# One PSUM bank moved between two rings: three banks for scores, four for maxima

### Which function is being tuned?

```python
def _lepe_attn(q, k, v, cw, cbias, H_sp, W_sp):
    ...
    qw = to_win(q) * scale
    kw = to_win(k)
    ...
    lepe = jax.lax.conv_general_dilated(vwin, cw, (1, 1), 'SAME', feature_group_count=cb)
    ...
    attn = jax.nn.softmax(jnp.einsum('whnd,whmd->whnm', qw, kw), axis=-1)
    o = jnp.einsum('whnm,whmd->whnd', attn, vw) + lepe
```

### What does the change do?

Banks 0 to 2 now form ScalarE's ring and banks 3 to 6 VectorE's; bank 7 still holds the output sum. The starting values of the two semaphores that count emptied banks follow the sizes of the rings; that of `d_cb`, which has its place in the experts, stays at 3.

```diff
-A_BANKS, V_BANKS = 4, 3
+A_BANKS, V_BANKS = 3, 4
...
-                    3: [a_nm, d_sc],
-                    A_BANKS: [s_ae]}
+                    3: [a_nm, d_sc, s_ae]}
...
-                    4: [a_xn],
-                    V_BANKS: [s_ve, d_cb]}
+                    4: [a_xn, s_ve],
+                    3: [d_cb]}
```

### What did one profiled run look like?

The page is one execution under the profiler, slowest core; times in us unless marked ns, Lnnn a source line. Parts: engine busy times, 40 slices in busy tenths (PEclk is TensorE's granted clock), DMA queues, the critical chain, the costliest instruction groups (busy, mean ns, idle before and its releaser), DMA issues. The chain is left out here.

```text
span 6013.9 us, 112536 instructions
## 1 busy us (share of the span) xinstructions
PE 5506.1 (92%) x31662; PEld 2061.3 (34%) x31662; DVE 4564.8 (76%) x11509; ACT 3739.7 (62%) x8085; POOL 3681.0 (61%) x6550
## 2 busy tenths in 40 slices
PE   5999998987999998969999999969999989899998
PEld 3222333433223333442223324332233334344443
DVE  6888886557888885558888875478888865477776
ACT  5777776336777774356777773367777753355555
POOL 5777775126777772147777761167777741266666
PEclk7999999987999999979999999969999999888899
DMA  3111111122111111122111111121111111111111
GB/s 72 41 40 40 40 40 38 47 60 46 40 40 40 40 40 44 44 62 42 40 40 40 40 32 53 42 65 40 40 40 40 40 39 46 43 46 42 40 45 32
DMA packets 330230, 262.75 MB, mean 44 GB/s; under 512 B 89744, under 2 KB 288208, under 8 KB 329680
## 3 DMA queue, kind: packets, MB, share of 16 engines
q1 hardware_dynamic: 329680, 256.35, 18.6%
HBM read 69.39 MB, written 50.33 MB: 20 GB/s over the span
## 5 line engine op out<-in xcount | busy, mean ns | idle before, releaser
L1105 DVE TENSOR_REDUCE mx<-ps 128x1 f32<-128x512 f32 x4096 | 2543.4, 683 | 399.1 <-PE ps L643 389.1
L910 ACT ACTIVATE work<-ps 128x512 f32<-128x512 f32 x4096 | 2109.1, 601 | 400.3 <-PE ps L635 391.0
L643 PE MATMUL ps<-work 64*128 64x512 f16 x4096 | 1456.1, 389 | 70.3 <-DMA work<-parts 30.6
L635 PE MATMUL ps<-work 64*128 64x512 f16 x4096 | 1348.9, 380 | 0.0
L629 PE MATMUL ps<-work 64*128 64x512 f16 x4096 | 1275.6, 380 | 4.5 <-issue 4.2
L1405 POOL TENSOR_TENSOR cv_acc<-cv_acc,cv_tmp 128x192 f32<-128x192 f32 (+1 forms) x1792 | 1125.3, 628 | 0.0
L1399 POOL TENSOR_SCALAR cv_tmp<-vT,cw 128x192 f32<-128x192 f32 (+1 forms) x2048 | 893.7, 440 | 319.7 <-POOL cv_acc L1405 319.7
L672 PE MATMUL ps<-work,vaug 128*20 128x512 f32 x8192 | 1080.7, 600 | 1.7 <-ACT work L910 1.7
L973 ACT ACTIVATE work<-ps,cols 128x512 f32<-128x512 f32 x512 | 351.8, 687 | 759.4 <-PE ps L762 755.8
L1314 POOL TENSOR_TENSOR lnr<-mv,konst 128x4 f32<-128x4 f32 (+1 forms) x224 | 45.5, 203 | 1038.1 <-DVE mv L1055 1038.1
L643 PEld LDWEIGHTS ps<-work 64*128 64x128 f16 x4096 | 381.0, 94 | 694.5 <-DVE mx L1105 449.3
(11 more groups left out here) (131 smaller groups left out, 7126.7 us busy)
## 6 DMA issues: line engine op xcount, KB each, us to landing
work<-parts SPq DMA_DIRECT2D x4096, 32.0 KB, 2.0
work<-in_x SPq DMA_DIRECT2D x128, 128.0 KB, 2.7
xn_scratch<-work SPq DMA_DIRECT2D x128, 128.0 KB, 2.4
imgT<-xn_scratch SPq DMA_DIRECT2D x128, 128.0 KB, 2.8
imgT<-in_x SPq DMA_DIRECT2D x128, 128.0 KB, 2.7
x_scratch<-imgT SPq DMA_DIRECT2D x128, 128.0 KB, 2.3
att<-x_scratch SPq DMA_DIRECT2D x32, 512.0 KB, 4.3
out<-work SPq DMA_DIRECT2D x32, 512.0 KB, 3.5
```

The lines of the kernel that those rows point to most:

```text
L635: pe.matmul(a_bank(n), units[rows, :], qmax[rows, t.T.q % 2, h, :], start=False, stop=True, tile_position=(HALF * odd, 0), skip_group_chec ...
L643: pe.matmul(v_bank(n), qcat[rows, win.q, mh, P * mi:P * mi + P], kcat[rows, win.q, mh, :], start=True, stop=True, tile_position=(HALF * od ...
L910: act.activation(probs[:, (U * t.nT + u) % PROBS, :], a_bank(n), ACT.Exp).then_inc(s_ae, 1)
L1105: dve.tensor_reduce(mx[:, win.q % 2, odd, 0, unit:unit + 1], v_bank(n), AX.X, ALU.max, negate=True) \
```

### How long did it take before?

| what | us |
|---|---|
| median of three runs | 6005.08 |
| profiled execution: time, span | 6016.04, 6013.9 |
| TensorE busy over the span | 5506.1 (92%) |
| VectorE busy | 4564.8 (76%) |
| ScalarE busy | 3739.7 (62%) |
| GpSimd busy | 3681.0 (61%) |

### Faster or slower?

Run time went up by 3.8%.

The changed kernel takes 6240.18 us (median of four runs, 6237.46 to 6254.3) against 6010.07 us for the kernel before in the same set of runs: a ratio of 1.038, 95% interval 1.0355 to 1.0406. That is 230 us longer, and both profiled kernels execute the same 112536 instructions.

A forecast was written before the change was run, and what follows sets the result against it. TensorE's in-order stream was taken to bound the attention. New waits at the score banks, 0.04, 0.31, 0.49 and 0.38 us, make 1.22 us a slot, 312 us over 256 windows: forecast 6310 us, range 6200 to 6390.

The forecast's parts named there:

- TensorE sets the pace in the attention, and ScalarE and VectorE have room: Attention: TensorE busy 194 of 200 us at full clock, so how long its ordered stream is held at a bank counts.
- The new wait is an exponential of 0.60 us and some 0.05 us for the signal: Score ring, last group: fourth score waits for the first exponential, starting at 701.36 instead of 700.89; last half 0.38 us later.
- Nothing gives this back later: Attention, behind each group: exponentials start relative to TensorE's stream, so the full 1.22 us a slot stays lost.
- The sum: Four groups of a slot: 0.04, 0.31, 0.49 and 0.38 us added, together 1.22 us a slot, 312 us over 256 windows.
- One slot stands for all 256 windows: Attention: the 1.22 us read for a slot was applied to 256 windows, giving 312 us.
- If the bank comes free 0.1 us earlier, 230 us are left: Score ring: a bank free 0.1 us earlier than the sum has it leaves about 0.9 us a slot, or 230 us.
- The change removes the old stalls at the maxima, 0.75 us a slot: Maxima ring: fourth maximum's waits for VectorE, about 0.4, 0.16, 0.1 and 0.09 us by group, go.
- The strongest way to the other side: Score ring: exponentials free the first bank in time, only removed stalls count, near 5815 us; faster by over 0.2%: 0.03.

### Why was the prediction right in its direction, and too high?

The main cause: with three score banks the fourth score of each group must wait until ScalarE has read the first score of the same group. That exponential takes 0.601 us and, in the last group of a slot, begins 0.70 us into the group, while the fourth score started 0.88 us into it in the kernel before. TensorE, which paces the attention and runs its instructions in order, is held there until 1.35 us, about half a microsecond. What shows it: with three banks in both rings, that is with the score bank taken away and no maxima bank added, the kernel took 6240.99 us, the time of the changed kernel (6240.18); with exponentials of half the columns (0.381 us) the changed kernel took 6031.27 us, and the kernel before, with its four score banks, was not moved by them (6013.7 for 6012.05).

- *TensorE sets the pace in the attention, and ScalarE and VectorE have room.* Right for ScalarE: exponentials of half the columns took over 700 us of work from it in the kernel before, 2109 to 1353 us, and the kernel's time stayed. For VectorE no run tests it; there is only its busy time, 178 us of a stretch of 200 us.
- *The new wait is an exponential of 0.60 us and some 0.05 us for the signal.* Right to a hundredth: in the trace after, the fourth score starts 0.65 us after the exponential begins. With the half exponential of 0.381 us it starts 0.43 us after. The growth of the four groups of a slot (first, second, third, last) was forecast as 0.04, 0.31, 0.49 and 0.38 us, 1.22 us together; the same slots in the traces show 0.05, 0.33, 0.48 and 0.39 us, 1.25 us.
- *Nothing gives this back later.* This is the step that failed. The sum followed the stream only to the end of each group and took all behind it as moved by the same amount. Behind the third group stood a wait of 0.30 us a slot in the kernel before: the transposes of the output waited for a bank that VectorE had not yet emptied. TensorE now comes there about half a microsecond later relative to VectorE's maxima, and finds the bank empty; the values' products start 0.89 us after the group's last matmul instead of 1.23. That is 0.34 us by 256 windows, 87 us, and more than covers the 70 us by which the forecast of 6310 us was too high.
- *One slot stands for all 256 windows.* Not quite: the slot that was read lies in the second half of an image's windows, where the slot grew by 0.88 us. In the first half the third group grew by 0.40 us instead of 0.49, and the slot by 0.78 us. The two halves together give 212 us; some 20 us more lie in slots where the pipeline fills, empties or changes branch. These two misses worked against each other.
- *If the bank comes free 0.1 us earlier, 230 us are left.* That this second sum has the measured figure is luck: the bank came free when the main sum said, and the time came back elsewhere.
- *The change removes the old stalls at the maxima, 0.75 us a slot.* The waits are gone from the trace, but the fourth maxima bank did not earn that: with three maxima banks beside three score banks the kernel takes the same time, and what is left of such a wait (0.2 us in the first group) passes while TensorE waits for the exponential anyway. And the 0.1 us that was counted in the third group was never VectorE's: the fourth score waited there for ScalarE's copy of the rows of maxima (an idle time of 0.21 us of the weight loads). The sum itself is not hurt by this, as it compared where the last matmul of a group begins before and after; in words the credit went to the wrong bank.
- *The strongest way to the other side, that the exponential frees its bank in time*, did not come about; ScalarE releases it 0.65 us after it begins, where 0.18 us would have been needed.

On the length of an exponential, the Trainium skill, "ScalarE: Activation LUTs", section "What ACT_TABLE_LOAD costs", gives 186 ns + 0.833 ns for each column where scale and bias are constants; an estimate by that is 613 ns for 512 columns and 399 ns for 256. The traces have 601 and 381 ns, 2% and 5% less; the wait that cost the time follows the measured ones.

### What carries over to other kernels?

Count within one burst whether a ring of banks holds what the filling engine fills before the emptying engine has given back the first (the first score's bank came back 1.35 us into a burst in which the fourth was due at 0.88 us). The engine's busy share doesn't tell this: ScalarE was the less busy of the two emptying engines (62% for 76%), and it was the one that needed the bank. When a new wait moves an in-order stream, look at each wait that stands behind it: one that ends when another engine is done, at a time that doesn't move, shrinks or goes as the stream comes later. Here that gave back more than a quarter of the loss, 0.34 of 1.25 us a slot.

### What did the runs show of the hardware that was not expected?

The matmul busy time of a stretch, as the profile counts it, can rise while its work falls: 196.31 us of 200 with 1310 matmuls after the change, 194.05 with 1384 before, and 300.00 us of 300 with 2086 matmuls in the changed kernel with the short exponentials, where the kernel before, at the same pace, shows 290.84 us with 2076. The Trainium skill, "Trainium Kernel Development and Optimization", section "Performance Expectations", calls matmul busy time a bad metric because matmuls are pipelined, and points to the busy share of the weight loads; the trace agrees in direction: that share fell by 11% in this stretch (59.85 to 53.40 us), where the matmuls' count fell by 5%. It isn't a count of the work either: in the two stretches of 300 us it is 84.63 us with the short exponentials (2086 matmuls) and 89.36 us in the kernel before (2076).

Four exponentials in a row take less than four times one: 2.06 us where four of 0.601 us would be 2.40 us, and 0.97 us where three of 0.381 us would be 1.14 us (the fourth of these waited for TensorE). Only the first one of the row decides when the fourth score starts, and nothing runs ahead of it in the row, so TensorE waits for its whole length: 0.65 us from its start to the score's.
